# Four gated attention and expert layers on one core: two norms in a row as one, first-half norms and residuals inside the last attention batches, filler matmuls at the ends

## The chip, the cores and the metric

The kernel runs on one core of one Trainium2 chip. The metric is device time in microseconds (us) of one execution. Before the change it is 951.75 us, the median of three runs (951.13 to 952.1).

The engines are PE (TensorE), ACT (ScalarE), DVE (VectorE), POOL (GpSimd) and SP, which only issues DMAs. Each works through its own queue in order, and they wait for one another by semaphores. TensorE's clock is granted at 1.2 or 2.4 GHz; the profile gives it as a share of the full one.

## The reference

The state `x` has 8 x 128 tokens of 128 features, and the context has 8 x 77 rows of 128 features. Four layers follow one another, each an attention and a mixture of eight experts, both behind a norm and both gated:

```python
x = x + tanh(g_xattn[l]) * xattn_l(layernorm(x), ctx)
x = x + tanh(g_ffn[l]) * ffn_l(layernorm(x))
```

- Layer one has sparsemax attention with 16 heads of 8, and layer two has softmax attention with 16 heads of 8 and a bias.
- Layer three has 16 heads of 64. Its attention norms its input again, with a gain and a bias of its own: `layernorm(layernorm(x)) * gamma + beta`.
- Layer four has 8 heads of 64. It norms its input again in the same way, attends over context and tokens together, and norms its output `y` with a gain and a bias before the gate.
- Each expert layer routes a token by a small router on the normed `x`: the best one (layer two) or two of the experts, or all with a shared one. An expert is `silu(x @ gate) * (x @ up) @ down`, in layer four `relu(x @ W1 + b) @ W2`.

## The kernel before, in words

Features lie on the 128 partitions, tokens on the free axis. `x`, `xn` (normed), `y` (attention's output) are 128 x 1024 in SBUF. HALF is 512 tokens, so each of them has two halves; a batch `b` is 128 of the tokens (B = 8). The program numbers the layers `l` = 0 to 3.

**Norms.** `LN` is a list of units, in the order in which they run; each is half of one norm. One unit is: centre (PE, L387 or L391: multiplied by I - 1/D), square (ACT, L994), spread (PE, L402: the mean over partitions), Ln and Exp(-0.5 ...) (ACT, L1016 and L1018), the product (DVE, L1552) and, where there is a gain, a multiply-add (DVE, L1555). The counters c_ps, sq_s, var_ps, ln_s, rs_s, xn_s count units, so every engine meets them in this order. Two banks of PSUM hold the centred halves, two the spreads.

**Start of attention, layers three and four (`attention_wide`).** `context_unit(l, r)` makes keys or values of the context in pairs of banks, 6 and 7 for even r (emptied by ACT), 4 and 5 for odd r (emptied by DVE), and `unit_free` makes PE wait until the pair is empty. Between them stand the norm LN_A of `x` and the norm LN_A2 of its result. Behind them `token_unit` makes the tokens' queries (and keys, in layer four).

**Loop over batches.** For each b, PE does the scores of b + 2, turns the shares of b (`turn`, four groups, L492), projects the weighed values of b - 1 (`project`, L540), makes a late value block, and weighs (`weigh`, L522, L528, L529). DVE takes the maximum, subtracts it, sums the exponentials, and copies the weighed values out of PSUM to `ot` (`weighed`, L1618, L1620). POOL multiplies by 1/sum (`wide_shares`, L1379). ACT exponentiates, copies the turned shares (`turned`, L1069) and the projected batch to `y` (`projected`, L1074, L1076). Layer two has the same in `attention_dense`: L824 turns, L834 weighs, L842 projects, POOL's shares are L1439.

**End of attention.** After the last `project`, DVE adds both halves of `y` to `x` (`residual`, L2029); in layer four `y` is normed first. Then both halves of `x` are normed (LN_F), and `experts` starts: 8 router products on PE (L948), `xh` = xn rounded (ACT, L1279), `xl` = xn - xh (DVE, `low_x`, L1932), and `route` on DVE (L1854 to L1921), a chain of some 25 small operations, each waiting for the one before. In it `rx_in` releases ACT's exponential (L1281), which is followed by the load of the silu table (L1283), the first silu (L1298, L1307) and on DVE the first hidden product (`hidden`, L1953, L1950). PE's `gate_up(0, k)` for k = 2 waits for that product, and its transposes of the shares (L957) wait for the end of `route`.

**Weights.** W is loaded by SP, and POOL splits it into a rounded part and a rest (`split_weights`: cast L1460, subtract L1462). In the kernel before, `split_layer(l)` waits for the layer's last `y`. Wh, Wl, xh and xl lie in memory that attention's tiles use too.

## Time and profile before

| | |
|---|---|
| median of three runs | 951.75 us |
| the profiled execution | 954.94 us |
| its span on the core | 952.8 us |
| PE busy in the span | 882.5 us |
| DVE, ACT, POOL busy | 639.8, 522.4, 317.8 us |

The profile is of one execution. Its rows give the start and duration of instructions from the span's start; in brackets stands how long the engine had been idle before and what ended that. A matmul's end is modelled, and it overlaps the next one, so the starts tell how densely PE works. A 32-bit matmul appears as two records. Where several instructions of a line are merged into one row, the duration is that of all together.

### The profile page before, as it was taken

How to read it: one execution, taken by the hardware profiler on the slowest of the kernel's cores; microseconds unless marked ns; L12 is line 12 of the kernel's file. 1: busy time of each engine (PE TensorE's matmuls, PEld its weight loads, DVE VectorE, ACT ScalarE, POOL GpSimd, SP SyncE). 2: the span in 40 equal slices, each digit the busy share in tenths (PEclk: the TensorE clock that was granted, in tenths of full speed). 3: DMA queues.
4: the chain of work that ended last, by engine and by line, in shares of the span. 5: the costliest groups of instructions: out<-in, count | busy, mean ns of one | idle time of the engine just before them, and what ended most of it. 6: DMA issues, size and time to landing. Idle time of an engine off the chain costs nothing.

```text
span 952.8 us, 15127 instructions
## 1 busy us (share of the span) xinstructions
PE 882.5 (93%) x5236; PEld 601.7 (63%) x5236; DVE 639.8 (67%) x913; ACT 522.4 (55%) x911; POOL 317.8 (33%) x271
## 2 busy tenths in 40 slices
PE   6899999889999898899999999987999999789998
PEld 3444544467876575688888557865775468556665
DVE  4666566378886564788787466737996688346654
ACT  5665576546565444465555634444666356445654
POOL 4402000325542333365461002232761044405551
PEclk9888999899999999899999999999999999979999
DMA  7000000001110000101100000000101000001100
GB/s 272 1 2 2 2 1 2 26 25 50 50 47 20 1 1 2 67 34 54 45 0 34 0 1 2 1 15 20 51 20 42 0 2 1 34 11 45 42 2 23
DMA packets 7114, 24.96 MB, mean 26 GB/s; under 512 B 1424, under 2 KB 1808, under 8 KB 6800
## 3 DMA queue, kind: packets, MB, share of 16 engines
q1 hardware_dynamic: 7056, 24.19, 7.4%
q8 instruction: 36, 0.59, 0.3%
q14 instruction: 22, 0.18, 0.1%
HBM read 23.66 MB, written 0.52 MB: 25 GB/s over the span
## 4 chain that ended last, share of the span: by engine, by line
PE 70%; DVE 18%; ACT 6%; issue 4%; DVEq 1%; POOL 1%; DMA 0%; ACTq 0%; SPq 0%
PE ps L910 7%; PE ps L912 7%; PE ps L911 7%; PE ps L930 4%; PE ps L932 3%; PE ps L931 3%; PE ps L927 3%; DVE hl L1969 3%; PE ps L474 3%; PE ps L492 3%; PE ps L444 2%; PE ps L540 2%; DVE ib L1688 2%; PE ps L668 2%; PE ps L387 2%
## 5 line engine op out<-in xcount | busy, mean ns | idle before, releaser
L1969 DVE TENSOR_TENSOR hl<-hb,hh 128x512 fp32r<-128x512 f32 x176 | 175.2, 996 | 15.2 <-ACT hh L1318 14.7
L910 PE MATMUL ps<-xh,Wh 128*128 128x512 f32 x352 | 166.4, 473 | 9.9 <-DVE hb L1953 5.7
L912 PE MATMUL ps<-xh,Wl 128*128 128x512 f32 x352 | 141.3, 401 | 0.0
L911 PE MATMUL ps<-xl,Wh 128*128 128x512 f32 x352 | 140.8, 400 | 0.0
L1460 POOL CAST Wh<-W 128x512 fp32r<-128x512 f32 (+2 forms) x64 | 47.1, 735 | 270.9 <-PE ps L912 128.5
L1298 ACT ACTIVATE gs<-ps 128x512 f32<-128x512 f32 x112 | 66.9, 598 | 92.7 <-PE ps L912 92.7
L1953 DVE TENSOR_TENSOR hb<-ps,gs 128x512 f32<-128x512 f32 x112 | 77.1, 688 | 44.0 <-ACT gs L1298 42.0
L1318 ACT ACTIVATE hh<-hb 128x512 fp32r<-128x512 f32 x160 | 99.8, 624 | 7.9 <-DVE hb L1953 4.1
L1470 POOL TENSOR_TENSOR x<-x,tt 128x512 f32<-128x512 f32 x56 | 78.1, 1395 | 66.0 <-DVE tt L1984 36.1
L1462 POOL TENSOR_TENSOR Wl<-W,Wh 128x512 fp32r<-128x512 f32 (+2 forms) x64 | 93.8, 1466 | 5.1
L1379 POOL TENSOR_TENSOR pw<-pw,col 128x1232 f32<-128x1232 f32 (+1 forms) x16 | 41.4, 2585 | 160.2 <-DVE col L1607 160.2
L910 PEld LDWEIGHTS ps<-xh,Wh 128*128 128x128 f32 x352 | 68.7, 195 | 34.0 <-issue 13.6
L911 PEld LDWEIGHTS ps<-xl,Wh 128*128 128x128 f32 x352 | 68.5, 195 | 19.1 <-issue 6.9
L912 PEld LDWEIGHTS ps<-xh,Wl 128*128 128x128 f32 x352 | 68.2, 194 | 15.6
L930 PE MATMUL ps<-hh,Wh 128*128 128x512 f32 x176 | 71.0, 403 | 4.5 <-DVE hl L1969 4.5
L932 PE MATMUL ps<-hh,Wl 128*128 128x512 f32 x176 | 68.8, 391 | 0.0
L931 PE MATMUL ps<-hl,Wh 128*128 128x512 f32 x176 | 68.6, 390 | 0.0
L1309 ACT ACTIVATE hb<-ps,vec 128x512 f32<-128x512 f32 x64 | 43.8, 688 | 39.5 <-PE ps L912 32.8
L1069 ACT ACTIVATE pt<-ps 77x512 f32<-77x512 f32 x64 | 34.4, 587 | 33.6 <-PE ps L492 33.4
L930 PEld LDWEIGHTS ps<-hh,Wh 128*128 128x128 f32 x176 | 33.0, 188 | 17.8 <-DVE hl L1969 9.4
L1324 ACT ACTIVATE cbs<-ps 128x512 f32<-128x512 f32 x64 | 37.7, 589 | 11.8 <-PE ps L896 11.8
L1984 DVE SCALAR_TENSOR_TENSOR tt<-ps,vec,cbs 128x512 f32<-128x512 f32 x32 | 23.9, 746 | 25.4 <-PE ps L927 25.4
(268 smaller groups left out, 1686.8 us busy)
## 6 DMA issues: line engine op xcount, KB each, us to landing
W<-in_w SPq DMA_DIRECT2D x8, 768.0 KB, 4.3
W<-in_w SPq DMA_DIRECT2D x8, 576.0 KB, 3.7
W<-in_w SPq DMA_DIRECT2D x8, 512.0 KB, 3.2
W<-in_w SPq DMA_DIRECT2D x8, 384.0 KB, 3.0
wa<-in_wa SPq DMA_DIRECT2D x1, 2048.0 KB, 10.7
wa<-in_wa SPq DMA_DIRECT2D x1, 1024.0 KB, 12.7
x<-in_x SPq DMA_DIRECT2D x1, 512.0 KB, 3.8
wa<-in_wa SPq DMA_DIRECT2D x2, 256.0 KB, 4.4
```

The costliest lines, as they stand in the source:

```text
L910: pe.matmul(o, Wh[p][:, ws], xh[:, hs], start=True, stop=False)
L911: pe.matmul(o, Wh[p][:, ws], xl[:, hs], start=False, stop=False)
L912: m = pe.matmul(o, Wl[p][:, ws], xh[:, hs], start=False, stop=True)
L930: pe.matmul(o, Wh[p][:, ws], hh[:, i % 4, :], start=(c == 0), stop=False)
L931: pe.matmul(o, Wh[p][:, ws], hl[:, i % 4, :], start=False, stop=False)
L932: pe.matmul(o, Wl[p][:, ws], hh[:, i % 4, :], start=False, stop=(c == n - 1)).then_inc(dn_ps, 1)
L1298: act.activation(gs[:, i % 2, :], ps[:, i % 2, :], ACT.Silu).then_inc(g_s, 1)
L1318: act.activation(hh[:, i % 4, :], hb[:, i % 4, :], ACT.Copy).then_inc(hh_s, 1)
L1462: g.tensor_tensor(l_, w_, h_.bitcast(F32), ALU.subtract).then_inc(done, 1)
L1470: g.tensor_tensor(xs, xs, tt[:, h, :], ALU.add).then_inc(pa_s, 1)
L1953: v.tensor_tensor(hb[:, i % 4, :], up, gs[:, i % 2, :], ALU.mult).then_inc(h_s, 1)
L1969: v.tensor_tensor(hl[:, i % 4, :], hb[:, i % 4, :], hh[:, i % 4, :].bitcast(F32), ALU.subtract).then_inc(hl_s, 1)
```

## The change

- Layers three and four: LN_A2 goes. The first norm takes the second into its Ln: `Ln((1 + EPS) * v + EPS^2)` in place of `Ln(v + EPS)`, with gain and bias in the same unit.
- The residual and the norm of the first half of the tokens (and, in layer four, of the first half of `y`) move into the last batches of attention, on all engines; `xh` and `xl` of the first half follow there. The first four router products and `gate_up(0, 0)` stand before the second half's norm or inside it.
- `stay_warm(n)` on PE: n matmuls whose result nobody reads, at the ends of attention.
- Layer three: weighed values are copied out in two halves, each with its own count, and the banks of late values and heads change places.
- Layer two: keys and values are issued ahead of the two centres.
- `split_layer(l)` waits for the layer's first `y`. For that, the tiles of attention two lie apart from Wh, Wl, xh, xl.
- `route`: the shifted logits `L` and `rx_in` come before the one-hot of the maximum; `low_x` of the first half leaves the start of `experts`.

```diff
+            sb_dense("apart", [128, 4 * 1536 + 2 * T])
             k1 = sb_dense("k1", [128, B, SK])
...
         Wh, Wl = ([sb(f"{k}{p}", [128, 1536], F32R) for p in range(2)] for k in ("Wh", "Wl"))
+        xh, xl = (sb(k, [D, T], F32R) for k in ("xh", "xl"))
         hh, hl = (sb(k, [128, 4, HALF], F32R) for k in ("hh", "hl"))
-        xh, xl = (sb(k, [D, T], F32R) for k in ("xh", "xl"))
         gs = sb("gs", [128, 2, HALF])
...
-        LN_A, LN_A2, LN_F, LN_Y = [], {}, [], None
+        LN_A, LN_F, LN_Y, TWICE = [], [], None, set()
         for l in range(4):
-            LN_A.append(ln_pair(x, xn))
+            LN_A.append(ln_pair(x, xn, *{2: (G2, B2), 3: (LG3, LB3)}.get(l, ())))
+            if l >= 2:
+                TWICE |= {LN_A[l], LN_A[l] + 1}
             if l == 0:
                 context()
-            if l == 2:
-                LN_A2[l] = ln_pair(xn, xn, G2, B2)
-            if l == 3:
-                LN_A2[l] = ln_pair(xn, xn, LG3, LB3)
-                LN_Y = ln_pair(y, y, OG3, OB3)
-            LN_F.append(ln_pair(x, xn))
+            if l < 3:
+                LN_F.append(ln_pair(x, xn))
+        LN_Y = len(LN)
+        LN_F.append(LN_Y + 1)
+        for h in range(2):
+            half = slice(h * HALF, h * HALF + HALF)
+            LN.append((y[:, half], y[:, half], HALF, OG3, OB3))
+            LN.append((x[:, half], xn[:, half], HALF, None, None))
         AFF = [sum(1 for u in LN[:i] if u[3] is not None) for i in range(len(LN) + 1)]
+
+        def f_unit(l, h):
+
+            return LN_F[l] + (2 * h if l == 3 else h)
...
+
+        def parts_of(l, b):
+
+            return 2 * b if l == 2 else 2 * B + b
...
+            def stay_warm(n):
+
+                for i in range(n):
+                    pe.matmul(ps[:, 4, 0:256], identb[:], sel[:, 0:2, :].rearrange("p a n -> p (a n)"), start=True, stop=True)
...
                 n = B * (l - 2) + b
-                if l == 2 and i == 0:
-                    pe.wait_ge(ot_s, n)
+                if l == 2:
+                    pe.wait_ge(ot_s, parts_of(l, b))
+                    if i:
+                        pe.wait_ge(va_s, late_rows(l, b))
                 else:
...
                     pe.wait_ge(ua_s, by_act(l, GAP[l]) + 1)
-                value_bank(l, b + AHEAD[l], i, 7 if l == 2 and i == 0 else 6).then_inc(vf_ps, 1)
+                value_bank(l, b + AHEAD[l], i, 7 if l == 2 else 6).then_inc(vf_ps, 1)
...
                 n, d = B * (l - 2) + b, 64
-                pe.wait_ge(ot_s, n)
+                pe.wait_ge(ot_s, parts_of(l, b))
                 if b == 0:
...
                             pe.wait_ge(pt_s, 4 * n + h // 4 + 1)
-                        if h == 0 and late(l, b):
-                            pe.wait_ge(va_s, late_rows(l, b))
-                        if h == 8:
+                        if h == 0:
                             pe.wait_ge(y_s, 2 * B + 1 + n)
-                            if late(l, b):
-                                pe.wait_ge(vv_s, late_rows(l, b))
-                        o = ps[64 * a:64 * a + 64, 7 if h < 8 else 6, c % 4 * 128:c % 4 * 128 + 128]
+                        if h == 8 and late(l, b):
+                            pe.wait_ge(vv_s, late_rows(l, b))
+                        o = ps[64 * a:64 * a + 64, 6 + h // 8, c % 4 * 128:c % 4 * 128 + 128]
                         m = pe.matmul(o, vw2[:, b, h * d:h * d + d], pt[0:SK, h * 128:h * 128 + 128], start=True, stop=True)
+                        if h == 7:
+                            m.then_inc(pv_ps, 1)
                     else:
...
-                pe.wait_ge(ot_s, n + 1)
+                pe.wait_ge(ot_s, parts_of(l, b) + 1)
                 if l == 3 and late(l, b):
...
                 for c in range(C):
-                    at = c * 128 if l == 3 else (c // 4 ^ 1) * 512 + c % 4 * 128
-                    m = pe.matmul(ps[:, 6, 0:128], w[:, O0 + c * 128:O0 + c * 128 + 128], ot[:, at:at + 128],
+                    if c == 4:
+                        pe.wait_ge(ot_s, parts_of(l, b) + 2)
+                    m = pe.matmul(ps[:, 6, 0:128], w[:, O0 + c * 128:O0 + c * 128 + 128], ot[:, c * 128:c * 128 + 128],
                                   start=(c == 0), stop=(c == C - 1))
...
                 layernorm_spreads(LN_A[l])
-                context_unit(l, 2)
-                context_unit(l, 3)
-                layernorm_centers(LN_A2[l], lambda i: ln_done(pe, LN_A[l] + i))
-                context_unit(l, 4)
-                context_unit(l, 5)
-                layernorm_spreads(LN_A2[l])
-                for r in range(6, SHADOW[l]):
+                for r in range(2, SHADOW[l]):
                     context_unit(l, r)
...
                         late_values(l, b, 0)
+                    if b == B - 2:
+                        pe.wait_ge(lw_s, B * (l - 1))
+                        if l == 3:
+                            pe.wait_ge(y_s, B * 3 + B // 2 + 1)
+                            center_unit(LN_Y)
+                        else:
+                            pe.wait_ge(x_rdy, 4 * l + 1)
+                            center_unit(f_unit(l, 0))
+                    if b == B - 1 and l == 3:
+                        pe.wait_ge(x_rdy, 4 * l + 1)
+                        center_unit(f_unit(l, 0))
                     turn(l, b, 2)
                     turn(l, b, 3)
+                    if b == B - 2:
+                        spread_unit(LN_Y if l == 3 else f_unit(l, 0))
+                    if b == B - 1 and l == 3:
+                        spread_unit(f_unit(l, 0))
                     if late(l, b):
...
                     weigh(l, b)
+                stay_warm(7)
                 project(l, B - 1)
...
                 w = wa[1]
+                pe.wait_ge(cbs_s, 2 * E + 2)
                 for h in range(2):
                     pe.matmul(ps[:, 6 + h, 0:CXH], w[:, 128:256], cxf[:, h * CXH:h * CXH + CXH], start=True, stop=True).then_inc(k1_ps, 1)
+                pe.wait_ge(t_sum, 2 * E + 2)
                 for b in range(B):
...
                         m.then_inc(v1_ps, 1)
+                    if b % 4 == 1:
+                        pe.wait_ge(x_rdy, 3 + b // 4)
+                        center_unit(LN_A[1] + b // 4)
...
                         dense_lower(b, 0)
+                    else:
+                        pe.wait_ge(e1_s, 2 * B)
+                        pe.wait_ge(x_rdy, 5)
+                        center_unit(f_unit(1, 0))
                     dense_turn(b - 1, 2)
...
                         dense_lower(b, 1)
+                    else:
+                        spread_unit(f_unit(1, 0))
                     if b >= 2:
...
                     dense_values(b - 1)
+                stay_warm(6)
                 dense_project(B - 1)
...
-                for t in range(B):
-                    if t == B // 2:
-                        ln_done(pe, LN_F[l] + 1)
-                    m = pe.matmul(ps[:, 7, t * E:t * E + E], xn[:, t * S:t * S + S], rw[:, l, :], start=True, stop=True)
+                def logits(t):
+                    return pe.matmul(ps[:, 6 if l == 1 else 7, t * E:t * E + E], xn[:, t * S:t * S + S], rw[:, l, :], start=True, stop=True)
+
+                for t in range(B // 2):
+                    logits(t)
+                if l == 3:
+                    pe.wait_ge(y_s, B * 4 + 1)
+                    center_unit(LN_Y + 2)
+                    stay_warm(4)
+                    spread_unit(LN_Y + 2)
+                    stay_warm(18)
+                if l:
+                    pe.wait_ge(x_rdy, 4 * l + 2)
+                    center_unit(f_unit(l, 1))
+                    stay_warm(4)
+                    spread_unit(f_unit(l, 1))
+                    pe.wait_ge(xl_s, 2 * l + 1)
+                    gate_up(0, 0)
+                    stay_warm(4)
+                ln_done(pe, f_unit(l, 1))
+                for t in range(B // 2, B):
+                    m = logits(t)
                 m.then_inc(lg_ps, 1)
-                pe.wait_ge(xl_s, 2 * l + 1)
-                for k in range(3):
+                if l == 0:
+                    pe.wait_ge(xl_s, 1)
+                for k in range(1 if l else 0, 3):
                     gate_up(0, k)
...
                 elif l == 1:
-                    layernorm_centers(LN_A[1], lambda i: pe.wait_ge(x_rdy, 3 + i))
                     dense_inputs()
...
                 attention(l)
-                if l == 3:
-                    layernorm(LN_Y, lambda i: pe.wait_ge(y_s, B * 3 + (i + 1) * B // 2 + 1))
-                if l:
-                    layernorm(LN_F[l], lambda i: pe.wait_ge(x_rdy, 4 * l + 1 + i))
                 experts(l)
...
                 act.wait_ge(var_ps, u + 1)
-                act.activation(lnv[:, u % 2, 0:n], ps[:, ln_banks(u)[1], 0:n], ACT.Ln, bias=eps[:, 0:1]).then_inc(ln_s, 1)
+                scale, bias = (1.0 + EPS, eps2) if u in TWICE else (1.0, eps)
+                act.activation(lnv[:, u % 2, 0:n], ps[:, ln_banks(u)[1], 0:n], ACT.Ln, scale=scale, bias=bias[:, 0:1]).then_inc(ln_s, 1)
                 act.wait_ge(ln_s, u + 1)
...
+            def high_x(l, h):
+                hs = slice(h * HALF, h * HALF + HALF)
+                ln_done(act, f_unit(l, h))
+                act.activation(xh[:, hs], xn[:, hs], ACT.Copy).then_inc(xh_s, 1)
+
...
                         late_values(l, b)
+                    unit = None
+                    if b == B - 2:
+                        unit = LN_Y if l == 3 else f_unit(l, 0)
+                    if b == B - 1 and l == 3:
+                        unit = f_unit(l, 0)
+                    if unit is not None:
+                        square_unit(unit)
                     turned(l, b, 2)
                     turned(l, b, 3)
+                    if unit is not None:
+                        root_unit(unit)
                     if l == 3 and late(l, b):
...
                         exps(l, b + 2)
+                high_x(l, 0)
                 projected(l, B - 1)
...
                         dense_exp(b, 0)
+                    else:
+                        square_unit(f_unit(1, 0))
                     dense_turned(b - 1, 2)
...
                         dense_exp(b, 1)
+                    else:
+                        root_unit(f_unit(1, 0))
                     if b >= 2:
...
                 dense_weighed(B - 1)
+                high_x(1, 0)
                 dense_projected(B - 1)
...
                 attention(l)
-                if l == 3:
-                    layernorm(LN_Y)
-                if l:
-                    layernorm(LN_F[l])
+                for u in {0: (), 3: (LN_Y + 2, f_unit(3, 1))}.get(l, (f_unit(l, 1),)):
+                    square_unit(u)
+                    root_unit(u)
                 experts(l)
...
             def split_layer(l):
-                g.wait_ge(y_s, B * (l + 1) + 1)
+                g.wait_ge(y_s, B * l + 2 if l else B + 1)
                 for p in range(2):
...
                 n = B * (l - 2) + b
-                v.wait_ge(pv_ps, n + 1)
                 v.wait_ge(out_ps, n)
-                if l == 2:
-                    v.tensor_copy(ot[:].rearrange("p (i c) -> p i c", i=2), ps[:, 6:8, :]).then_inc(ot_s, 1)
-                else:
-                    v.tensor_copy(ot[:, 0:512], ps[:, 7, :]).then_inc(ot_s, 1)
+                for i in range(2 if l == 2 else 1):
+                    v.wait_ge(pv_ps, parts_of(l, b) + i + 1)
+                    v.tensor_copy(ot[:, i * 512:i * 512 + 512], ps[:, 6 + i if l == 2 else 7, :]).then_inc(ot_s, 1)
...
                 layernorm(LN_A[l])
-                context_unit(l, 3)
...
-                layernorm(LN_A2[l])
-                for r in range(7, SHADOW[l], 2):
+                for r in range(3, SHADOW[l], 2):
                     context_unit(l, r)
...
                         late_values(l, b)
+                    if b == B - 1:
+                        ln_unit(f_unit(l, 0))
                     weighed(l, b)
+                    if b == B - 3 and l == 2:
+                        residual(l, 0)
+                    if b == B - 2 and l == 3:
+                        ln_unit(LN_Y)
+                        residual(l, 0)
+                low_x(l, 0)
...
                         dense_sums(b, 1)
+                    if b == B - 1:
+                        residual(1, 0)
+                ln_unit(f_unit(1, 0))
+                low_x(1, 0)
...
-
+                def top(values, m):
                     step(v.reduce_max(m, values, AX.X))
+
+                def first(values, m, oh):
+
...
                 v.wait_ge(lg_ps, l + 1)
-                logits = ps[:, 7, 0:B * E].rearrange("p (t e) -> p t e", e=E)
...
                     step(v.tensor_copy(val, logits))
-                first_max(val, m1, oh1)
+                top(val, m1)
                 if l:
...
                     v.sem_inc(rx_in, 1)
+                first(val, m1, oh1)
+                if l:
                     between(0)
...
                     step(v.scalar_tensor_tensor(out=w2, in0=oh1, scalar=NEG, in1=val, op0=ALU.mult, op1=ALU.add))
-                    first_max(w2, m2, oh2)
+                    top(w2, m2)
+                    first(w2, m2, oh2)
                     if l != 2:
...
                     if k == 0:
-                        low_x(1)
+                        low_x(l, 1)
                         hidden(0, 0)
...
-                low_x(0)
+                if l == 0:
+                    low_x(0, 0)
                 route(l, between)
```

## Rows read from the trace of the kernel before

**Rows 1.** The page's part 1: busy us, share of the span, instructions.
```profile
PE 882.5 (93%) x5236; PEld 601.7 (63%) x5236; DVE 639.8 (67%) x913; ACT 522.4 (55%) x911; POOL 317.8 (33%) x271
```

**Rows 2.** Busy time by stretch: stretch, length, each engine; granted clock, DMA share, GB/s.
```profile
386.00:396.00 10.00, 6.87 (x19) 4.89 (x18) 7.71 (x20) 4.37 (x7) 2.88 (x3) 0.68 0.32 116
...
576.00:618.00 42.00, 42.00 (x460) 35.14 (x457) 29.38 (x29) 17.56 (x30) 10.61 (x5) 1.00 0.01 2
634.00:644.00 10.00, 7.65 (x39) 4.77 (x39) 3.91 (x6) 5.24 (x9) 6.46 (x8) 1.00 0.12 39
...
829.00:847.00 18.00, 14.86 (x36) 8.32 (x36) 10.41 (x26) 6.96 (x12) 2.52 (x4) 0.62 0.15 55
```

**Rows 3.** Groups of instructions by form: busy us, mean ns, idle before.
```profile
L1552 DVE TENSOR_TENSOR xn<-ps,rstd 128x512 f32<-128x512 f32 x20 | 13.8, 692 | 33.5 <-ACT rstd L1018 23.7 <-ACT rstd L1010 9.8
L1016 ACT ACTIVATE lnv<-ps,eps 128x512 f32<-128x512 f32 x20 | 13.6, 678 | 9.8 <-PE ps L402 9.8
L1018 ACT ACTIVATE rstd<-lnv 128x512 f32<-128x512 f32 x20 | 12.6, 630 | 0.7
L994 ACT ACTIVATE sq<-ps 128x512 f32<-128x512 f32 x20 | 11.8, 597 | 19.2 <-PE ps L387 19.2
L1555 DVE TENSOR_SCALAR xn<-xn,vec 128x512 f32<-128x512 f32 x4 | 2.2, 546 | 0.1
```

**Rows 4.** Timeline, start of layer three: start us, us, engine, line, operation [idle before].
```profile
535.94 0.67 ACT L1035 ACTIVATE kw<-ps 128x616 f32<-128x616 f32 x1
...
536.18 1.88 PE L387 MATMUL ps<-xn,const 128*128 128x512 f32 x4
```

**Rows 5.** Timeline, end of layer two's attention and start of its experts.
```profile
370.46 1.10 PE L824 MATMUL ps<-const,p 128*77 128x128 f32 x8 [0.85 <-POOL p L1439]
...
376.89 0.37 ACT L1245 ACTIVATE y<-ps,vec 128x128 f32<-128x128 f32 x1 [1.25 <-PE ps L842]
...
384.35 2.71 POOL L1462 TENSOR_TENSOR Wl<-W,Wh 128x1024 fp32r<-128x1024 f32 x1
384.73 0.21 DVE L1874 COPY rt<-ps 128x64 f32<-128x64 f32 x1
...
385.23 1.90 DVE L1855 TENSOR_TENSOR rt<-rt,rc 128x64 f32<-128x64 f32 x1
...
391.59 0.69 DVE L1953 TENSOR_TENSOR hb<-ps,gs 128x512 f32<-128x512 f32 x1 [1.45 <-ACT gs L1298]
...
393.16 0.63 PE L910 MATMUL ps<-xh,Wh 128*128 128x512 f32 x1
...
393.59 0.63 PE L911 MATMUL ps<-xl,Wh 128*128 128x512 f32 x1
...
397.56 0.62 PE L957 MATMUL ps<-identb,c 128*32 128x128 bf16 x8
```

**Rows 6.** Timeline, end of layer three's attention and start of its experts.
```profile
633.29 1.23 DVE L1618 COPY ot<-ps 128x1024 f32<-128x1024 f32 x1 [4.92 <-PE ps L522]
...
636.66 0.37 ACT L1074 ACTIVATE y<-ps,vec 128x128 f32<-128x128 f32 x1 [4.64 <-PE ps L540]
...
644.36 0.23 DVE L1874 COPY rt<-ps 128x64 f32<-128x64 f32 x1 [0.55 <-PE ps L948]
...
648.51 0.75 DVE L1950 SCALAR_TENSOR_TENSOR hb<-ps,vec,gs 128x512 f32<-128x512 f32 x1 [1.54 <-ACT gs L1307]
```

**Rows 7.** Timeline, end of layer four's attention, norm of y, start of its experts.
```profile
816.82 1.10 PE L492 MATMUL ps<-const,pw 128*77 128x128 f32 x8 [1.10 <-POOL pw L1379]
...
823.63 0.28 ACT L1076 ACTIVATE y<-ps 128x128 f32<-128x128 f32 x1 [3.27 <-PE ps L540]
...
828.42 1.32 DVE L1555 TENSOR_SCALAR y<-y,vec 128x512 f32<-128x512 f32 x1
...
841.51 0.23 DVE L1864 TENSOR_TENSOR rt<-ps,row 128x64 f32<-128x64 f32 x1 [1.07 <-PE ps L948]
```

**Rows 8.** One line's instructions: ns min/median/max, first and last start us, forms.
```profile
L699 PE MATMUL ps<-warm x226: 272/273/421, 22.6 to 168.5; 128*128 128x256 bf16 x113
```

73 lines of the change are left out of this document (32 added, 41 removed).

## The prediction

> **What bounds the kernel now.** The page comes first: PE is busy 93% of the span [rows 1]. An average says little here, since the span is a chain of stages, so the stretches come next. The loop over batches in layer three has PE busy all of its 42.00 us [rows 2]: there only fewer PE columns help. The two stretches after an attention, 386 to 396 and 829 to 847, have PE busy 6.87 of 10 and 14.86 of 18 us at a granted clock of 0.68 and 0.62 [rows 2]. These are short serial chains: residual, centre, square, spread, Ln, Exp, product, logits, router. One engine works, four wait, and the clock falls to 1.2 GHz, at which each matmul costs double. Last comes the timeline of each stretch that the diff touches: three attention ends (layers two, three, four) and three attention starts. The rest (layer one, all expert loops) is untouched, and I cost it at nothing.
>
> **Prices.** A norm of one half is two PE matmuls, each in two records of 0.59 us that overlap: four take 1.88 us in all, so they start (1.88 - 0.59)/3 = 0.43 apart, and one matmul occupies PE for 0.86 us [rows 4]. ACT adds 0.60 (square), 0.68 (Ln), 0.63 (Exp), DVE 0.69 and, with a gain and bias, 0.55 [rows 3]. With handoffs of 0.03 to 0.1 us, residual to finished norm is about 5 us in series.
>
> **Starts of layers three and four.** LN_A2 goes: two centres and two spreads, 4 x 0.86 = 3.44 us of PE work per layer [rows 4], in a stretch where PE has hardly a gap. Its ACT and DVE work goes too. What is late next: unit 4 needs unit 2's bank, which ACT empties at 535.94 to 536.61 behind Exp; unit 5 needs unit 3's, and DVE now does product, affine (0.55, moved up from LN_A2), product, affine first, so it empties at about 538.2. Before, the centres filled that hole. In layer three unit 4 waits 0.75 and unit 5 0.55, less 0.2 for a small gap that goes: **-2.3** (bounds -3.4, no stall, and -1.5, DVE later by another half unit). In layer four only unit 4 waits, 0.95, since its units last 1.72 (four records of 512 columns, like two centres): **-2.5** (-3.4 to -2).
>
> **Start of layer two.** Keys and values are now issued before the centres. PE fills its wait for x, but ACT's queue begins with both squares, and the second centre now stands behind six value products; key copies and bh follow behind that square. Ln starts at 309.0 where it was 308.9: **0** (-0.1 to +0.7; POOL's masked keys start 1.5 us later, hidden, as the first scores wait for queries).
>
> **Loop of layer three.** The weighed product is copied in two halves (0.69 each for 1.22). Late value 2 now shares bank 7 with value 1 and waits for ACT's copy, about 0.05 us in five batches: **+0.2** (0 to +0.5).
>
> **End of layer two.** Before: shares of the last half on POOL gate PE at 370.46, y lands at 376.89, router starts at 384.73, first hidden product is at 391.59, and PE reaches the transpose of the shares at 397.56 [rows 5]. After, on PE: centre (0.86) falls partly into the wait for POOL and ACT, spread (0.86) doesn't; projection 6 and values 7 follow 1.27 later; y lands at 378.15, 1.25 late. The six fillers stand where PE waits for ACT anyway. Each filler is one 256-column bf16 matmul, 0.27 us alone with its tail [rows 8], about 0.11 pipelined. Then DVE has low_x(0) and the residual, both with two SBUF operands, while POOL's splits, released by the first y and no longer by the last, run from 371.6 to about 383. Here the row matters: `is_equal` on 64 elements, 0.23 us elsewhere, took 1.90 and ended with POOL's subtract of 2.71 [rows 5]. I give these two 1.2 us in all. Residual ends at 380.2, the norm of half two at 384.9 (centre, 4.7), router starts at 386.0, that is 1.3 late. From there it gains: Ln's shift `L` and its signal stand ahead of the four one-hot steps (1.90, 0.52, 0.22, 1.07 before), and POOL no longer stretches those, so they take 0.23 each. Exp, table load (1.28), silu and low_x meet at 389.4 to 389.7 where DVE was at 391.59: -2 to -2.3. Then PE does two gate_up groups and a down group, 15 matmuls. At 1.2 GHz they start 0.43 apart (393.16, 393.59 [rows 5]), at 2.4 GHz half of that: 6.5 or 3.3 us. Before it was 5.2, the better part of it cold. Gain at the transpose -2.3 cold, -4 warm. I take **-3.0** (-5 to -1).
> The Trainium skill (SBUF - State Buffer, "SBUF: two separate sides") says that DVE and GpSimd lock a shared port pair for a whole instruction and the other fully blocks; the 1.90 us row ends within 0.1 us of POOL's, so the trace agrees. By it, an op could wait for a whole subtract; that is the second rival, worked out there from rows.
>
> **End of layer three.** Before: ot copy 633.29 (1.23), last y 636.66, router 644.36, hidden 648.51 [rows 6]. Residual(2,0) now runs on DVE in batch 5, delaying the reduce for POOL's last shares by 0.2 to 0.5; POOL had 0.84 us in hand. PE gets centre and spread in batch 6, +1.72, but projections 5 and 6 no longer wait for the whole copy (-0.3, -0.5), so weigh(7) starts 1.1 late; the last copy then ends 0.69 after weigh, not 1.23, with four of eight projection products already done: y is at 635.75, 0.9 early. One half norm is left, 5.6 us from the end of y's copy to xn, where two interleaved halves took 6.2; with 1.1 for the router's products it starts at 642.85, **1.5** early. `L` ahead of the one-hots: 1.0 more on ACT's side, hidden(0,0) 2.5 early. From there DVE's own router chain sets the end, unchanged: **-2.5** (-3.5 to -1.5).
>
> **End of layer four.** Before: POOL gates batch 7 at 816.82 (PE idle 1.10), y 823.63, router 841.51 [rows 7]: 17.6 us for two norms in series, mostly at half clock. After: batch 6 has y's norm, batch 7 x's. Centre and spread of batch 6 absorb the idle 1.10. But x's centre sits in PE's queue ahead of turn(7,2), turn(7,3) and weigh(7), and waits for copy, product, affine and residual of batch 6 on DVE: 818.15 + 0.69 + 0.6 + 0.75 = 820.3, PE stalls 1.1. With POOL's split in the same microseconds (before, the same affine took 1.32 [rows 7] for 0.55) it is up to 821.4. Then ln_unit of x stands before the last copy on DVE. y lands at 827.3 to 828.4, so **3.4 to 4.5 late**. What is left: centre, square, spread, Ln, Exp, product, affine, residual (6.6), then centre to product (4.7), logits (1.1): 12.4 at full clock. Router at 839.7 to 840.8, -1.8 to -0.7; the 18 fillers (1.9 us) end before the residual does. The following DVE router chain (8.1) is unchanged. **-1.0** (-3.4 to +0.5, the latter with a further cold stretch).
>
> **Sum.** 0 - 3.0 - 2.3 + 0.2 - 2.5 - 2.5 - 1.0 = -11.1 us. The profiled execution took 954.94 (span 952.8), 3.2 above the median of the three runs, 951.75; span becomes 941.7, and the median **940.6**. The sum of the favourable bounds is 933, of the unfavourable 947.
>
> **Rivals.** (A) *The clock holds throughout*: fillers and inlaid norms leave no fall at any end. Then layer two gives -5, layer four -3.4, layer three -3.5, starts -5.5: 17 us, **934.5**. For: 386 to 396 and 829 to 847 are cold now [rows 2]. Against: the wait for the first hidden product and for the router's shares has no filler. 0.2.
> (B) *POOL blocks DVE*, as above: residual(1,0), low_x, residual in layer two, affine and residual in layer four each wait for a subtract. Three at up to 1.4 (half of 2.71) and two at 1.3 over what I charged, minus 1.2: up to +5: **945.5**. For: the 1.90 and 1.32 rows. Against: POOL's casts leave gaps. 0.2.
> (C) *The first half isn't hidden*: in-order queues give back at each y what each router start gains (layer four shows it already: 3.4 late). Ends yield only `L`'s earlier signal, 1.0 and 1.5, starts 4.8: **944.5**. 0.07.
> (D) *Slower*: the stall before the inlaid centres drops the clock inside the last batches. PE work on the path from there to the router is 9.2 us in layer four (turn, spread, weigh, projection, logits, two norms), 6.6 in layers two and three. All of it doubled is +22.4, net +11: **963**. It decides from 11 us of doubled work, so all three ends must be cold. 636 to 643 has such waits without a fall, so 0.04.
> My forecast: 0.49.
>
> **Range and chances.** 934.0 to 946.5: A, B and C lie inside, D and half of the tails outside. A measurement here tells about 0.2%, or 1.9 us. Faster than 949.8 needs any 2 of 11 us: all but D and a little of C, 0.93; same 0.03; slower 0.04.
>
> **What would show it.** Starts: no L387 with xn as input, tokens 2.3 and 2.5 us earlier after the first context unit. Ends: y of batch 7 later by 1.25 and 3.4 to 4.5 in layers two and four, earlier by 0.9 in three; router start +1.3, -1.5, -0.7 to -1.8 on the same count. POOL's first splits begin right after its last shares. DVE rows over 1 us among residual, low_x or affine would mean B; a granted clock of 1.00 in all three ends, A. What breaks the sum most easily is an in-order wait that I placed wrongly in batches 6 and 7.

## The result and the profile after

The changed kernel takes 947.75 us, the median of seven runs (942.03 to 952.55); the kernel before takes 951.75 (948.57 to 953.58 in as many). The ratio is 0.9943, interval [0.9922, 0.9965]: 5.4 us faster. The forecast was 940.6, and its range ended at 946.5. The profiled execution took 951.33, its span 949.2, against 954.94 and 952.8: 3.6 us between two single executions. Medians take all executions; the ratios leave disturbed ones out, so the two can disagree (in e3 they do).

The page's busy times, to be read beside [rows 1]: PE's busy time is the same, with fillers where two norms were, and ACT's went down by 7 us with the squares, Ln and Exp of the norms that are gone.
```profile
PE 881.7 (93%) x5264; PEld 604.8 (64%) x5286; DVE 635.4 (67%) x918; ACT 515.2 (54%) x899; POOL 316.0 (33%) x271
```
The stretches of [rows 2], same columns, in the trace after. Their edges cut the work at other places than before (layer four's lies 3.8 us further on in it), so only the clock compares: 0.84 where it was 0.68, 0.80 where it was 0.62. Warmer, but not warm.
```profile
386.00:396.00 10.00, 7.61 (x32) 5.53 (x31) 6.75 (x22) 5.42 (x10) 0.00 (x0) 0.84 0.10 41
576.00:618.00 42.00, 42.00 (x452) 34.75 (x452) 28.29 (x31) 19.49 (x34) 11.24 (x5) 1.00 0.01 1
634.00:644.00 10.00, 8.24 (x44) 5.46 (x42) 3.25 (x10) 4.24 (x7) 0.00 (x0) 1.00 0.00 0
829.00:847.00 18.00, 11.64 (x49) 6.87 (x47) 10.22 (x33) 5.85 (x10) 0.00 (x0) 0.80 0.00 1
```
What compares is the way between events that every kernel has. Per layer: the **start**, from the last update of x to the first y; the **loop**, to the last y; the **end**, to the router's first operation; the **route**, to DVE's copy of the transposed shares, from where the expert loop is fed. Each number is a difference of two starts of rows. In layer two of before, end = 384.73 - 376.89 = 7.84 [rows 5]. The second trace of before (g4) and the second of after (e1) show what repeats. Layers two, three and four, us:

| kernel | start 2, 3, 4 | layer two: loop, end, route | three | four |
|---|---|---|---|---|
| before | 29.25, 51.44, 50.21 | 44.31, 7.84, 13.49 | 55.70, 7.70, 14.29 | 46.67, 17.88, 8.85 |
| before, g4 | 31.13, 51.44, 51.22 | 44.36, 7.84, 13.48 | 55.70, 7.69, 14.30 | 46.60, 17.82, 8.86 |
| after | 30.30, 48.58, 48.76 | 45.57, 10.76, 9.66 | 56.03, 7.41, 13.26 | 50.81, 13.26, 9.26 |
| after, e1 | 32.97, 51.81, 48.76 | 45.55, 10.71, 9.67 | 56.04, 7.42, 13.00 | 50.80, 13.27, 8.86 |

Loop, end and route repeat within 0.1 us (a route within 0.4). From first y to shares they add up to 65.64 before and 65.99 after in layer two, 77.69 and 76.70 in three, 73.40 and 73.33 in four. The three attention ends, each with its loop and route, brought 0.7 us together, where 6.3 were forecast. The starts don't repeat, in either kernel; of that below.

**Layer two's end** in the trace after, start, duration, engine, line:
```profile
378.37 2.66 POOL L1532 TENSOR_TENSOR Wl<-W,Wh 128x1024 fp32r<-128x1024 f32 x1
```
```profile
381.64 1.16 PE L406 MATMUL ps<-x,const 128*128 128x512 f32 x2 [2.81 <-DVE x L1633]
382.60 1.05 PE L427 MATMUL ps<-sel,identb 128*128 128x256 bf16 x4
383.49 2.07 PE L411 MATMUL ps<-sq,const 128*128 128x512 f32 x2
...
392.60 0.61 PE L955 MATMUL ps<-xh,Wh 128*128 128x512 f32 x1 [2.32 <-DVE hb L2044]
393.01 0.63 PE L956 MATMUL ps<-xl,Wh 128*128 128x512 f32 x1
...
397.83 0.62 PE L1021 MATMUL ps<-identb,c 128*32 128x128 bf16 x8
```
```profile
378.76 2.82 DVE L1633 SCALAR_TENSOR_TENSOR x<-y,tg,x 128x512 f32<-128x512 f32 x1
...
388.83 0.23 DVE L1967 COPY rt<-ps 128x64 f32<-128x64 f32 x1 [1.15 <-PE ps L991]
...
391.85 0.69 DVE L2044 TENSOR_TENSOR hb<-ps,gs 128x512 f32<-128x512 f32 x1 [0.41 <-ACT gs L1369]
```
The residual of the second half (L1633) started at 378.76 and took 2.82 us, for 0.75 alone: POOL's subtraction held it until 381.03. PE was idle 2.81 us for it, the clock fell, and the spread behind took 2.07 us instead of 1.12. The router started at 388.83, 4.1 us later than in [rows 5] (1.2 of that is the later y, 2.9 the longer end), and the first hidden product at 391.85 against 391.59. Behind its second wait of 2.32 us PE ran cold again, products 0.41 to 0.43 apart, as before.

**Layer three's end**, to be read beside [rows 6]:
```profile
630.97 1.50 DVE L1702 COPY ot<-ps 128x512 f32<-128x512 f32 x2 [3.49 <-PE ps L542]
```
```profile
629.76 1.97 PE L542 MATMUL ps<-pt,vw 77*64 77x128 f32 x32
631.66 0.94 PE L427 MATMUL ps<-sel,identb 128*128 128x256 bf16 x7
632.43 1.95 PE L563 MATMUL ps<-ot,wa 128*128 128x128 f32 x16
```
```profile
641.83 0.23 DVE L1967 COPY rt<-ps 128x64 f32<-128x64 f32 x1 [1.15 <-PE ps L991]
...
644.95 0.75 DVE L2041 SCALAR_TENSOR_TENSOR hb<-ps,vec,gs 128x512 f32<-128x512 f32 x1 [0.51 <-ACT gs L1378]
```
Seven fillers stand where the first half of the projection could have run: half of `ot` was ready at 631.66, the projection began at 632.43, when all of it was. The same projection in before:
```profile
634.57 2.05 PE L540 MATMUL ps<-ot,wa 128*128 128x128 f32 x16 [1.33 <-DVE ot L1618]
```
From router to hidden product it is 3.12 us, against 4.15.

**Layer four's end**, to be read beside [rows 7]:
```profile
817.05 1.12 PE L406 MATMUL ps<-x,const 128*128 128x512 f32 x2 [1.20 <-DVE x L1633]
...
822.80 1.16 PE L563 MATMUL ps<-ot,wa 128*128 128x128 f32 x8
...
831.06 1.13 PE L406 MATMUL ps<-x,const 128*128 128x512 f32 x2 [1.57 <-DVE x L1633]
```
```profile
835.42 0.69 DVE L1622 TENSOR_TENSOR xn<-ps,rstd 128x512 f32<-128x512 f32 x1 [4.41 <-ACT rstd L1071]
837.26 0.23 DVE L1957 TENSOR_TENSOR rt<-ps,row 128x64 f32<-128x64 f32 x1 [1.15 <-PE ps L991]
```
The wait for the inlaid centre of x is there (1.20), and the last y came 50.81 us behind the first instead of 46.67. The chain from it to the router, two half norms, took 13.26 us with the clock at 1.00; two whole ones took 17.88, in good part at half clock ([rows 2]: 0.62).

### The profile page after: what moved, and what is told of

Its sections match the earlier page's. It is cut to its first block, busy times and chain, and to the rows that moved or that the text cites. A ratio compares the mean times of both kernels' runs of the same rounds, so it can differ in the third digit from the quotient of the medians.

```text
span 949.2 us, 15206 instructions
## 1 busy us (share of the span) xinstructions
PE 881.7 (93%) x5264; PEld 604.8 (64%) x5286; DVE 635.4 (67%) x918; ACT 515.2 (54%) x899; POOL 316.0 (33%) x271
## 4 chain that ended last, share of the span: by engine, by line
PE 72%; DVE 17%; ACT 5%; issue 4%; DVEq 1%; DMA 0%; POOL 0%; ACTq 0%; another core or an unknown queue 0%; SPq 0%
PE ps L955 8%; PE ps L957 7%; PE ps L956 7%; PE ps L975 4%; PE ps L977 3%; PE ps L976 3%; PE ps L512 3%; PE ps L972 3%; PE ps L494 3%; DVE ib L1775 2%; PE ps L464 2%; PE ps L563 2%; DVE hl L2060 2%; PE ps L701 2%; PE ps L542 2%
```

## The experiments

Twelve runs follow, in groups of four, each group beside fresh runs of before. The changed kernel's two medians, 947.75 and 951.02, lie 3 us apart, so what a single edit is worth is read from loop, end and route, and the whole only says whether it contradicts that.

### First four: is it the split, the fillers, the inlaying?

**e1**, the changed kernel unchanged.


> The changed kernel itself, looked at once more. Theory 1 (the end of layer two decides): the times fall into two groups, 942 to 943 and 948 to 953, and a profile of the faster group has PE at 1.00 from 380 to 396, the router of layer two starting 2 to 4 us earlier relative to the last y, where the first profile had 10.1 us from the residual's start. Rival (layer one, which the change leaves alone, has two courses): both groups show the same lengths in layers two, three and four within 0.5 us, and the difference of some 8 us lies before the first update of x, at 300 us.


Measured: 951.02 (945.68 to 959.49, 12 runs), ratio 0.9982 [0.9948, 1.0017]. Of the same kernel, the run with the highest mean clock, 0.980, took 945.68, and one with 0.962 took 959.49. In the trace the start of layer two took 32.97 us, that of layer three 51.81. Neither theory is borne out as it stands: layer two's end is what it was (10.71), so it doesn't decide between the times, and the starts differ by 3 us, which the rival excluded. What the rival says of layer one is true of other traces, below. Over these twelve runs the change is worth 1.7 us, with an interval from 5.0 faster to 1.6 slower.

**e2**, in layer two POOL's split waits for the last y again:
```
-                g.wait_ge(y_s, B * l + 2 if l else B + 1)
+                g.wait_ge(y_s, B * l + 2 if l > 1 else B * (l + 1) + 1)
```


> Layer two's weight splits on POOL wait for the last y again; all else as changed. Theory 1: the residual of the second half, 2.82 us while POOL subtracts, takes 0.75, low_x of the first half 0.7 for 1.46; the router of layer two starts 2.1 to 2.8 us earlier, the clock falls later or not at all, but POOL then stretches the one-hot steps (up to 1.9 us as before the change) and gate_up waits for the split: net 0 to -3 us against the changed kernel. Rival (the port costs nothing on the path): layer two's length from update of x to update of x stays at 227.6 within 0.5 us.


Measured: 949.18, ratio 0.997 [0.9939, 1.0]. The end fell from 10.76 to 7.48, and the route grew from 9.66 to 12.55: the sum went from 65.99 to 65.59. By its length alone the rival isn't excluded; the rows exclude it. POOL and DVE in this trace:
```profile
378.23 0.75 DVE L1633 SCALAR_TENSOR_TENSOR x<-y,tg,x 128x512 f32<-128x512 f32 x1 [0.41 <-ACT y L1313]
...
385.31 0.23 DVE L1967 COPY rt<-ps 128x64 f32<-128x64 f32 x1 [1.22 <-PE ps L991]
385.57 0.22 DVE L1944 TENSOR_REDUCE rc<-rt 128x8 f32<-128x64 f32 x1
385.82 1.92 DVE L1970 TENSOR_TENSOR rt<-rt,rc 128x64 f32<-128x64 f32 x1
387.89 0.40 DVE L1948 TENSOR_TENSOR rt<-rt,rc 128x64 f32<-128x64 f32 x1
388.33 1.31 DVE L1949 TENSOR_TENSOR rt<-rt,const 128x64 f32<-128x64 f32 x1
```
```profile
378.38 1.49 POOL L1530 CAST Wh<-W 128x1024 fp32r<-128x1024 f32 x1 [6.64 <-ACT y L1313]
...
385.28 2.38 POOL L1532 TENSOR_TENSOR Wl<-W,Wh 128x1024 fp32r<-128x1024 f32 x1
```
The residual is free, and the router's operations are held instead, the first until POOL's subtraction ends at 387.66. The split only picks its victim: started early it hits the residual, started late the shift `L`.

**e3**, no fillers at all.


> All of stay_warm is left out; all else as changed. If the fillers keep the clock up, the ends of layers two and four get 1 to 4 us longer each and the kernel comes to 950 to 956. If they only stand in PE's way once the clock has fallen (four fillers between centre and spread took 1.05 us and more in layer two), it is 1 to 2 us faster than the changed kernel's slower group, 948 to 950. If neither, within 0.5 us in each layer.


Measured: 957.04 (945.09 to 962.85, 7 runs), ratio 0.9943 [0.9888, 0.9999]. In the trace layer four's end is 15.98 instead of 13.27, which is what its fillers bring. Layer two is the same in sum (45.56, 11.89, 8.60): without fillers the clock stood at 0.50 from 380 to 388, so the end is 1.1 us longer, and then it held at 1.00 through the wait for the hidden product, so the route is as much shorter. The fillers moved the fall there and didn't remove it. In layer three the loop is 0.6 us shorter (55.42): there the fillers delay y. So each of the two theories holds in one layer.

**e4**, the kernel before with the merged norms of layers three and four as its only change.


> The kernel before with only the two norms in a row made one (layers three, four). From the prediction: -2.3 in layer three and -2.5 in layer four, 4.8 us faster than before, 947 us. From the changed kernel's trace (first y of layer three 2.9 earlier relative to the update of x, of layer four 1.5): -4.3 us. Rival: the centres and spreads were covered by evictions, less than 1 us.


Measured: 949.42, ratio 0.9953 [0.9928, 0.9978], 4.5 us and as much as the whole change; 4.8 were expected. Its starts of layers three and four are 50.19 (with a fall of the clock to 0.62 at its end) and 47.34. From first y to shares it has 65.67, 77.83 and 73.54 us, as before. So inlaid norms, early shift, earlier split and fillers together earned nothing that the times can show, and 0.7 us in the traces.

### Next four: the start's order, the two waits, the block

**f1**, layer two's start in the order of before (`layernorm_centers` first, then `dense_inputs`).


> The changed kernel with layer two's start issued in the order of before: both centres of the norm first, then the keys and the values. In four executions with the new order, or with the old one behind a different end of layer one, the way from the last update of layer one's x to the first y of layer two took 29.97, 30.23, 30.30, 32.97 us, against 29.25 before. Theory order: the new order costs it, because the keys run at once and the second half's centre comes behind them (305.85, 1.7 us later than in before); then this stretch comes back to 29.2 to 29.6 us. Theory clock: the granted clock falls to about 0.6 for the 4 us behind the last products of the experts whatever stands in the queue, the stretch stays at 30 to 30.3 us, and up to 33 in some executions. By either the whole kernel changes by less than 1 us against the changed kernel (about 950 us).


Measured: 948.39, ratio 0.9941 [0.9924, 0.9959]; the start took 29.62 us, with a fall of the clock at its beginning that after and e2 have too (30.30, 30.23). The old order with the same fall stands in three more traces: 30.02 (f4), 29.52 (g3), 29.97 (e4). By the means, 29.8 against 30.3, the order costs 0.5 us where the clock falls there, about half of what the theory expected and within what the fall itself varies. In f2's trace it doesn't fall, and the new order takes 28.94.

**f2**, fillers in the waits that had none:
```
                 for k in range(1 if l else 0, 3):
+                    if k == 2:
+                        stay_warm((0, 18, 20, 8)[l])
                     gate_up(0, k)
                 step(0, 0)
+                stay_warm((0, 0, 16, 6)[l], 7)
                 pe.wait_ge(c3_s, l + 1)
```


> The changed kernel with more fillers: 18, 20 and 8 ahead of the third product of the first expert in layers two, three and four (where PE waited 2.32, 2.56 and 1.18 us), and 16 and 6 ahead of the transposes of the shares in layers three and four (waits of 2.40 and 0.98 us). Theory clock: the granted clock of the 8 us behind these waits rises from 0.60 to 0.75 to near 1, so the nine products behind the first wait take 0.23 us each instead of 0.43 and the way from the last y to the copy of the transposed shares gets 1.5 to 2 us shorter in layer two and 1 to 1.5 in layers three and four: about 4 us in all. Rival chain: the shares come from a chain on DVE that doesn't look at PE's clock, and the fillers only take the place of idle time; then these stretches stay within 0.5 us and the whole stays at 950 us. Rival delay: the clock is down before the fillers start, each then takes twice its time, and the products behind them start up to 2 us later.


Measured: 946.48, ratio 0.9936 [0.9907, 0.9965]. Layer two's route went from 9.66 to 8.59 (its end took 11.05, so the sum only fell to 65.19). Layer three's stayed, 13.29, and layer four's too, 9.27. In layer three the clock now holds, where after has 0.68 from 644 to 648, which shows that it didn't matter there:
```profile
636.00:640.00 4.00, 3.64 (x27) 2.77 (x26) 3.10 (x11) 3.20 (x5) 0.00 (x0) 1.00 0.00 0
640.00:644.00 4.00, 2.50 (x11) 1.75 (x10) 3.62 (x14) 1.56 (x3) 0.00 (x0) 1.00 0.01 2
644.00:648.00 4.00, 3.36 (x29) 2.51 (x28) 3.53 (x9) 0.69 (x1) 1.88 (x2) 1.00 0.02 6
648.00:652.00 4.00, 3.61 (x18) 2.62 (x16) 2.86 (x5) 1.48 (x3) 0.00 (x0) 1.00 0.00 0
```
So the clock theory holds for layer two and the rival, the chain on DVE, for layer three. Over all traces with the early shift and the early split, layer two's route is 8.59 or 8.60 in the five in which the clock held behind this wait (e3 without any filler among them), and 9.66 or 9.67 in the five in which it fell. In layer four the clock fell in spite of the fillers, and the route stayed within 0.5: nothing told them apart there.

**f3**, in layer two POOL splits the second expert only behind the residual:
```
                 for p in range(2):
+                    if p == 1 and l == 1:
+                        g.wait_ge(x_rdy, 4 * l + 2)
                     split_weights(l, p, 0)
```


> The changed kernel, except that in layer two POOL splits the second expert's weights only once the second half's residual is done. In the changed kernel that residual took 2.82 us and ended together with POOL's subtraction (378.37, 2.66 us); alone it takes 0.75. Theory block: the residual now takes 0.75 us, the centre behind it starts 2 us earlier, PE's wait of 2.81 us goes and with it the fall of the clock at 381.5, and the router starts 2 to 3 us earlier behind the last y (10.76 to about 8). What comes of it at the copy of the shares: 1.5 to 2.5 us if the fall of the clock is gone too, under 0.5 us if the wait for the first hidden half grows by as much (as it did with the later split: 2.32 to 4.77 us). Rival: the residual isn't held by POOL but by something else that the trace doesn't name, and it keeps 2.8 us.


Measured: 947.95, ratio 0.9919 [0.9893, 0.9945]. The residual and what POOL does around it:
```profile
381.51 0.75 DVE L1635 SCALAR_TENSOR_TENSOR x<-y,tg,x 128x512 f32<-128x512 f32 x1 [0.41 <-ACT y L1313]
386.68 0.69 DVE L1624 TENSOR_TENSOR xn<-ps,rstd 128x512 f32<-128x512 f32 x1 [4.42 <-ACT rstd L1071]
```
```profile
382.45 1.04 POOL L1530 CAST Wh<-W 128x1024 fp32r<-128x1024 f32 x1 [2.11 <-DVE x L1635]
383.57 2.37 POOL L1532 TENSOR_TENSOR Wl<-W,Wh 128x1024 fp32r<-128x1024 f32 x1
```
DVE has nothing to do for 4.42 us behind the residual, and this longer pair of the split fits into that. The end is 7.41 instead of 10.76 and the route is unchanged at 9.66: 3.35 us for one wait. Of these, 2.36 are the residual's own end (1.15 us behind the start of the last y, for 3.51), and 1.0 is the norm behind it, which now runs at full clock. The clock stays at 1.00 up to 392; the second fall, behind the wait for the hidden product (2.34 us), is still there.

**f4**, the three edits together.


> The three edits of the other runs together: layer two's start in the order of before, the added fillers, and the later split of the second expert in layer two. If the theories order, clock and block all hold, layer two gets 1 us shorter at its start and 3 to 4 us at its end, layers three and four 1 to 1.5 us each: 944 to 946 us where the changed kernel has 950 to 951. If only the clock counts, and fillers move where it falls rather than whether, the sum of layers two to four stays within 1.5 us of the changed kernel's and the whole is 949 to 951.


Measured: 941.2 (938.95 to 943.27, 5 runs), ratio 0.9866 [0.9843, 0.9889]. Layer two: 45.57, 7.41, 8.60, so 61.58 from first y to shares, 4.4 less than after. The two gains add up. The 1 to 1.5 us expected of layers three and four each didn't come (76.72, 72.93), and yet the time is below the 944 to 946 expected: the ratio is worth 7 us more than the changed kernel's, for 4.4 us in the traces, so these five runs were in part lucky; g3 has twelve. PE in the wait that used to be cold, and the clock of the stretch:
```profile
386.13 2.14 PE L427 MATMUL ps<-sel,identb 128*128 128x256 bf16 x18
388.61 0.50 PE L950 MATMUL ps<-xh,Wh 128*128 128x512 f32 x1 [0.34 <-DVE hb L2045]
388.95 0.39 PE L951 MATMUL ps<-xl,Wh 128*128 128x512 f32 x1
...
392.37 0.62 PE L1019 MATMUL ps<-identb,c 128*32 128x128 bf16 x8
```
```profile
384.00:388.00 4.00, 4.00 (x32) 3.37 (x31) 2.39 (x9) 2.65 (x5) 0.16 (x1) 1.00 0.64 195
388.00:392.00 4.00, 3.66 (x17) 2.65 (x15) 3.65 (x13) 2.28 (x5) 0.00 (x0) 1.00 0.00 2
392.00:396.00 4.00, 3.92 (x23) 2.73 (x23) 3.10 (x6) 1.36 (x3) 0.00 (x0) 1.00 0.00 0
```
From the first product behind the wait to the transpose it is 3.8 us; in the trace after, mostly at half clock, 5.2.

### Last four: layer four, and the starts that don't repeat

**g1**, in layer four the norm of x's first half stands behind the loop, that of y stays inside. **g2**, the same on top of f4's edits. The core of it, on PE:
```
-                    if b == B - 1 and l == 3:
-                        pe.wait_ge(x_rdy, 4 * l + 1)
-                        center_unit(f_unit(l, 0))
...
-                stay_warm(7)
+                if l == 3:
+                    pe.wait_ge(x_rdy, 4 * l + 1)
+                    center_unit(f_unit(l, 0))
+                else:
+                    stay_warm(7)
                 project(l, B - 1)
```


> The changed kernel with layer four's norm of x's first half taken out of the last batch and put right behind the loop (its centre ahead of the last projection, its router columns behind the second half's centre of y); the norm of y's first half stays inside. In every execution so far the way from first to last y of layer four was 46.67 us without the inlaid norms and 50.81 with both, and the way from the last y to the router 17.9 and 13.27. Theory halves: each inlaid norm costs the loop about 2 us (its centre waits for a residual or an y, turns and copies stand behind it), so the loop comes to 48.5 to 48.9; behind the last y the norm of x's first half lies beside that of y's second half, which waits at each of its steps, so the end grows by less than 1 us: 13.3 to 14.3, and the layer gets 1 to 2 us shorter. Rival: the second inlaid norm costs the loop nothing, since PE waited there anyway, and the way behind the last y grows by 1 to 3 us; then the layer gets longer by as much.

> The same edit on top of the three edits that together gave 941.2 us (old order at layer two's start, added fillers, later split of the second expert in layer two). Theory halves: 939 to 941 us, layer four's loop and end 62.5 us in place of 64.1. Rival: 942 to 944.


Measured: g1 951.68, ratio 0.9988 [0.9967, 1.001]; g2 940.29, ratio 0.9886 [0.9844, 0.9928]. In both traces the loop is 47.54, 3.3 us shorter, more than expected, and the end 16.14 and 16.22, 2.9 longer. What the second inlaid norm costs the loop it gives back behind it: loop and end together are 63.7 us, for 64.1, and the routes vary by as much. The theory had the layer 1 to 2 us shorter, and the rival had a loop that doesn't change; neither is right. g2's 940.29 lies where the theory had it (939 to 941), by luck, since its trace has 63.76 for the 62.5 that this was to come from. g1's profiled execution had layer two's start at 36.12 us with five stretches of 4 us at half clock or little above, ahead of its edit.

**g3**, f4's kernel again.


> The three edits again, unchanged, beside the two others on one chip. Expected 941 to 943 us, with 61.6 us from the first y of layer two to the copy of its shares (66.0 in the changed kernel, 65.6 before) in this profiled execution too. If the 941.2 us were an accident of the few runs, the median comes out at 946 or more.


Measured: 942.75 (939.36 to 950.64, 12 runs), ratio 0.9907 [0.9878, 0.9936]; layer two from first y to shares 61.53. The version with the three edits is thus 0.9 to 1.3% faster than the kernel before. Of the changed one it is 4.4 us ahead in every trace of layer two; in the times f4's interval lies clear of the changed kernel's, and g3's overlaps it a little.

**g4**, the kernel before, for a second trace.


> The kernel before, unchanged, for a second trace of it. In eight traces of kernels with a change, the starts of layers two, three and four each took one of a few lengths: 28.9 to 30.3 or 32 to 34 us, 48.6 or 51.8, 47.3 or 48.8, the longer ones with a granted clock of 0.5 to 0.8 in one or two stretches of 4 us. The one trace of before shows 29.25, 51.44 and 50.21 with the clock at 1.00 throughout these starts. Theory accident: the same kernel can have these falls too, and this trace shows at least one of them, with 1 to 4 us more in that start. Theory density: the falls come from the denser queue of the changed kernels, and before's three starts again have a clock of 1.00 and repeat within 0.2 us.


Measured: 952.61. Loops, ends and routes as in the first trace, but the start of layer two 31.13 and that of layer four 51.22. A stretch of each of these two starts, with its fall:
```profile
314.80:318.80 4.00, 4.00 (x16) 3.11 (x16) 2.43 (x5) 1.01 (x2) 2.46 (x2) 0.51 0.00 0
...
765.30:769.30 4.00, 4.00 (x26) 3.27 (x23) 3.61 (x3) 1.55 (x4) 1.47 (x1) 0.57 0.00 0
```
The theory "accident" holds: the kernel before has these falls too. Layer three's start in e1, 3.2 us longer than in after, is the same thing elsewhere; PE is busy throughout it, at half clock for the most part:
```profile
575.60:579.60 4.00, 4.00 (x37) 3.86 (x34) 3.05 (x4) 0.00 (x0) 1.79 (x1) 0.52 0.00 0
579.60:583.60 4.00, 4.00 (x22) 3.74 (x21) 1.92 (x2) 1.40 (x3) 0.45 (x1) 0.62 0.01 2
```
Layer one, which the change leaves alone, varies most of all. The last update of x ahead of layer two starts at 303.33 us in the first trace of before and at 298.76 in the second; in f4 and g3, one kernel, it starts at 301.84 and 307.62, 5.8 of the 6.9 us between their spans. The same stretch in f4, then in g3:
```profile
80.00:100.00 20.00, 18.54 (x181) 8.13 (x173) 14.35 (x23) 13.13 (x27) 6.72 (x6) 1.00 0.00 1
```
```profile
80.00:100.00 20.00, 19.17 (x133) 7.66 (x131) 11.38 (x18) 10.04 (x21) 6.53 (x6) 0.59 0.00 1
```

## Why the prediction was wrong, point by point

It was wrong in size, in the terms of the ends: their waits and chains were priced too low. By the table, with each start taken from an execution in which the clock didn't fall in it (28.94 from f2, 48.57 from nine traces, 47.33 from four, against 29.25, 51.44 and 50.21), the change brings 0.3 + 2.9 + 2.9 us at the starts and 0.7 at the ends: 6.8 us. Forecast were 11.1. Measured are 5.4, interval 3.3 to 7.4 (1.7 in e1). Of the 4.3 us between 11.1 and 6.8, layer two's end makes 3.4, layer three's 1.3 and layer four's 0.9, and the starts give 1.3 back.

- **Starts of layers three and four**, -2.3 and -2.5: right, -2.9 both without a fall, inside the bounds. Unit 4 waited 0.32 us for ACT's copy in the trace after, where 0.75 were charged.
- **Start of layer two**, 0: right without a fall (-0.3). Where the clock falls at the x update, the new order costs 0.5 or so (f1).
- **End of layer two**, -3.0: this step failed; it came to +0.35. The steps to y were right (1.25 late forecast, 1.26 measured). The failed term is "I give these two 1.2 us in all", for low_x and the residual beside POOL's splits. They took 0.77 (low_x, 1.46 for 0.69) and 2.07 (the residual, in all six traces with this order) longer. The way to the router grew by 3.35 through it, by f3: 2.36 of wait and 1.0 through the fall of the clock in that wait, which had no term at all. With the block gone the layer stands at 62.62, -3.0 against before. That this is the number forecast is partly luck, since the forecast had already paid 1.2 for the block: in f3 the end is 7.41, where the prediction's 7.9 less 1.2 would be 6.7. The second rival had the right place but the wrong list: of its five operations `residual(1,0)` took 0.28 longer, low_x 0.77, layer four's residual 0.34 and its affine 0.04, and one residual did nearly all of it. Its sum was also off: three at 1.4 and two at 1.3, less 1.2, are 5.6 and not 5. The Trainium skill (SBUF - State Buffer, "SBUF: two separate sides") says that the engine which doesn't hold the port pair is fully blocked, for as long as an instruction lasts. The traces agree: in e2 the 64-element subtraction that takes 0.23 us ends 0.08 after POOL's. What I did wrong was to charge 1.2 us for both, less than half of one subtraction, while the schedule puts the two against each other in every run of this order.
- **The wait for the first hidden product**: the prediction says that it has no filler, as an argument against rival A, and yet gives a range from 2.3 cold to 4 warm for the transpose. It was cold, and that is 1.07 us at the copy of the shares (f2), less than the 1.7 between those two.
- **Loop and end of layer three**, +0.2 and -2.5: measured -1.0 together, -1.2 in e1 (76.46). Failed: "y 0.9 early". With the loop's +0.2 the last y should have come 0.7 earlier behind the first; it came 0.3 later, and in e3, without fillers, 0.3 earlier. Two things failed in it. The sum is wrong: weigh(7) 1.1 late, less 0.54 for the shorter copy, less some 0.95 for four of the eight projection products (eight took 2.05 us before), is 0.4 early and not 0.9. And the prediction counted those four products as done when the second half of `ot` is copied, but the seven fillers stand ahead of the projection in PE's queue: 0.6 us, by e3, whose y comes as early as the corrected sum says. Right: `L` ahead of the one-hots is worth 1.0 (3.12 against 4.15 from router to hidden), and DVE's own chain behind it is unchanged (10.14 us from hidden product to shares in both). The chain of one half norm was 7.41 from y to router, 0.3 more than the prediction had, and only 0.3 less than both halves interleaved: here the chain of latencies hardly got shorter when half of its work was taken out.
- **End of layer four**, -1.0: measured -0.07, or -0.5 in e1, where the route doesn't vary. y 4.14 late was inside 3.4 to 4.5; the router came at 64.07 behind the first y against 64.55, 0.5 early where 0.7 to 1.8 were given. The failed term is the chain from the last y to the router, 12.4 us in the prediction and 13.26 measured, with the clock at 1.00: centre to product of a half norm took 5.05 us (831.06 to 836.11), where 4.7 were priced, the copy of the last y (0.28) had no term, and the rest is 0.2. The same 4.7 stands in layer two's term, and in f3 that took 5.06. g1 says why there was little to win: taking one of the two norms out of the loop gives 3.3 and costs 2.9.
- **Rivals.** A (the clock holds throughout) is refuted: the clock fell in all three layers, in layers three and four behind the router's start. D (slower) is refuted. B was right in kind. C (in-order queues give back what the ends gain) is what layers three and four look like, where only the earlier `L` was left; it gave 944.5.
- **The range**, 934.0 to 946.5: its upper end took in the bounds of each term but no block and fall together; and it took single executions as if starts repeated within tenths, where g4 and e1 show 1 to 3 us in a start between executions of one kernel, and layer one moves by more.

Left open: whether the denser queue makes these falls more frequent. Layer four's start had one in 8 of 12 traces of changed kernels and in one of two of before; two are too few. Nor was it tried what sets them off, there or in layer one.

## What to carry to other kernels

When work of POOL is moved earlier, look at what DVE then does in the same microseconds: its work from SBUF to SBUF can wait for the end of POOL's whole instruction, so put the long one where DVE's chain stands on ACT or PE (here 4.42 us, 3.35 us gained by one wait). A serial chain of a norm costs its latencies, here 7.4 us for a half and 7.7 for both; taking half of its work into the loop ahead paid next to nothing here (layer four: 3.3 us for 2.9). A filler belongs in a wait that is followed by dense PE work on the path, and nowhere ahead of products that could already run.

## What the runs showed of the hardware

- **The block goes both ways, up to the end of the other's instruction, and small operations wait as long as large ones.** A 64-element subtraction on DVE took 1.92 instead of 0.23 behind a subtraction of POOL's that took 2.38. In e2 a cast on POOL that began 0.15 us into DVE's residual took 1.49 instead of 1.04. The copy from PSUM and the reduction just before (0.23, 0.22) ran inside the same subtraction and were not held. The same block sits in layer three's chain of shares in both kernels: a subtraction of 64 elements took 0.63 and a cast 1.28 behind the first split of POOL's loop, 1.5 us that nobody has taken out yet.
- **One kernel's time moves by 5 to 7 us either way, and the granted clock of the execution goes with it.** In e1's twelve runs 0.980 goes with 945.68 us, 0.959 to 0.962 with 956.85 to 959.49. The traces put the difference into a few stretches where the clock is at its lower level (0.50 to 0.53 where it fills them), some 20 us of them in g1's start of layer two, at places that change from execution to execution while the instructions don't. The Trainium skill (TensorE: Matmul & The Clock Gate, "Part 1: The HAM clock gate") says that the number of cold matmuls at the start of a kernel varies from run to run. The traces agree there (behind the first centre the next four records took 2.26 us in the first trace of before, 1.20 in the second), and they show that the falls in the midst of the kernel vary too. A difference of 2 us read from two single traces says little unless both have the clock at 1.00 in that stretch.
